# First norm by plain centrings and variances, and the channel attention's squares, norms and gate in another order

**Profiler page.** The page is one execution under the profiler, slowest core; times in us unless marked ns, Lnnn a source line. Parts: engine busy times, 40 slices in busy tenths (PEclk is TensorE's granted clock), DMA queues, the critical chain, the costliest instruction groups (busy, mean ns, idle before and its releaser), DMA issues.

```text
span 71.7 us, 2054 instructions; the slowest of 8 cores (70.7 to 71.7 us)
## 1 busy us (share of the span) xinstructions
PE 63.2 (88%) x878; PEld 35.9 (50%) x878; DVE 37.7 (53%) x106; ACT 42.4 (59%) x73; POOL 8.4 (12%) x20
## 2 busy tenths in 40 slices
PE   5966999999989998989988999998998899889550
PEld 2323756555776765636872655342524235388310
DVE  3610339994695405315955004633998992794040
ACT  3304793053543785567987805907978899427930
POOL 7105603007600070000000000000000000000000
PEclk9999999999999999999999999999999999999999
DMA  0979989100000000000000000000000000000002
GB/s 1 176 140 296 273 293 301 43 0 9 0 5 0 0 0 0 9 0 0 0 5 0 9 0 0 0 9 0 0 0 0 0 9 0 0 0 0 9 0 82
DMA packets 1449, 2.99 MB, mean 42 GB/s; under 512 B 288, under 2 KB 928, under 8 KB 1440
## 3 DMA queue, kind: packets, MB, share of 16 engines
q1 hardware_dynamic: 1296, 2.71, 14.4%
q10 hardware_dynamic: 144, 0.15, 0.6%
HBM read 2.71 MB, written 0.15 MB: 40 GB/s over the span
## 4 chain that ended last, share of the span: by engine, by line
PE 55%; ACT 16%; DVE 14%; DMA 6%; issue 4%; ACTq 1%; SPq 1%; DVEq 0%
PE ps L547 8%; DMA pack_x_sb<-pack_x 6%; PE ps L538 5%; PE ps L577 4%; PE ps L562 3%; PE ps L505 3%; PE ps L314 3%; ACT dt L782 3%; PE ps L556 3%; PE ps L373 2%; PE ps L528 2%; PE ps L637 2%; PE ps L325 2%; PE ps L431 2%; ACT L826 2%
## 5 line engine op out<-in xcount | busy, mean ns | idle before, releaser
L547 PE MATMUL ps<-x_tok,pack_d_sb 64*64 64x288 f32 x96 | 7.0, 412 | 0.1
L1027 DVE SCALAR_TENSOR_TENSOR yb<-xc,pack_c_sb,zs 128x576 f32<-128x576 f32 x4 | 3.2, 813 | 5.9 <-ACT xc L774 5.9
L314 PE MATMUL ps<-idle 128*128 128x128 f32 x40 | 6.0, 288 | 0.0
L314 PEld LDWEIGHTS ps<-idle 128*128 128x128 f32 x40 | 4.9, 191 | 1.6 <-issue 1.6
L547 PEld LDWEIGHTS ps<-x_tok,pack_d_sb 64*64 64x64 f32 x96 | 3.2, 132 | 3.5 <-issue 2.2
L774 ACT ACTIVATE xc<-ps,pack_c_sb 128x576 f32<-128x576 f32 x4 | 3.0, 740 | 3.3 <-PE ps L547 3.3
L373 PE MATMUL ps<-xa,pack_q_sb 128*32 128x288 f32 x36 | 4.8, 408 | 0.0
L373 PE MATMUL ps<-xb,pack_q_sb 128*32 128x288 f32 x36 | 4.8, 407 | 0.0
L782 ACT ACTIVATE dt<-ps,pack_c_sb 128x576 f32<-128x576 f32 x4 | 2.7, 736 | 2.5 <-PE ps L562 2.5
L321 PE MATMUL ps<-const-bfloat16-1.0 128*128 128x512 bf16 (+1 forms) x8 | 3.4, 598 | 0.8 <-PEq L1263 0.8
L538 PE MATMUL ps<-x_tok,pack_d_sb 32*64 32x288 f32 x96 | 3.7, 413 | 0.0
(11 more groups left out here) (216 smaller groups left out, 141.2 us busy)
## 6 DMA issues: line engine op xcount, KB each, us to landing
pack_r_sb<-pack_r SPq DMA_DIRECT2D x1, 966.5 KB, 8.2
pack_d_sb<-pack_d SPq DMA_DIRECT2D x1, 544.0 KB, 9.8
pack_c_sb<-pack_c SPq DMA_DIRECT2D x1, 373.5 KB, 10.7
pack_q_sb<-pack_q SPq DMA_DIRECT2D x1, 288.0 KB, 5.5
pack_b_sb<-pack_b SPq DMA_DIRECT2D x1, 154.5 KB, 4.4
pack_x_sb<-pack_x ACTq DMA_DIRECT2D x1, 144.0 KB, 2.7
pack_x_sb<-pack_x SPq DMA_DIRECT2D x1, 144.0 KB, 4.0
out<-fin SPq DMA_DIRECT2D x2, 72.0 KB, 1.6
```

Source lines behind the costliest of these rows:

```text
L314: mm(ps[:, b, 0:P], idle[:], idle[:], start=True, stop=True)
L547: last = mm(bank(2 * SLOT[d] + kind, HALF, part_rows(h)), w_conv[rows, k, block], window(d, k)[rows], start=(begins and k == 0), stop=(k = ...
L1027: v.scalar_tensor_tensor(out=yb[:, d], in0=xc[:, d], scalar=part("D"), in1=zs[:, d], op0=ALU.mult, op1=ALU.mult).then_inc(g_ready, 1)
```

**Timings so far.**

| | before |
|---|---|
| median of 2 runs, us | 74.31 (73.72 and 74.89) |
| the profiled execution: time, span of its slowest core, us | 73.59, 71.7 |
| granted TensorE clock, the 8 cores | 0.987 to 1.000 |
| busy PE, DVE, ACT, POOL, us | 63.2, 37.7, 42.4, 8.4 |
| PE busy from 5.20 to 11.90 us of the span | 6.05 of 6.70 |
| PE busy from 11.90 to 20.10 us | 7.91 of 8.20 |
| chain that ended last, share of the span | PE 55%, ACT 16%, DVE 14%, DMA 6%, issue 4% |
| second half of x landed, after its issue (SP) | 4.0 us |

**Computes.**

```python
x = gelu(ln2d(conv1x1(inp, p1_w, p1_b), n1_g, n1_b))     # the first norm, over 32 channels
x_cnn, attn_in = jnp.split(x, 2, axis=1)
x_cnn = gelu(dwconv3x3(x_cnn, dw_w, dw_b))
pooled = x_cnn.mean(axis=(2, 3), keepdims=True)
ch_ia = sigmoid(conv1x1(gelu(conv1x1(pooled, ci_w1, ci_b1)), ci_w2, ci_b2))   # the gate
# attention over channels, 8 heads of 2 channels
q, k, v = jnp.split(dwconv3x3(conv1x1(attn_in, qkv_w, qkv_b), qdw_w, qdw_b), 3, axis=1)
v = ch_ia * v                                  # then q, k, v as (b, head, 2, h*w)
q = q / jnp.maximum(jnp.linalg.norm(q, axis=-1, keepdims=True), 1e-12)
k = k / jnp.maximum(jnp.linalg.norm(k, axis=-1, keepdims=True), 1e-12)
attn = softmax(jnp.einsum('bhcn,bhdn->bhcd', q, k) * temp)
attn = jnp.einsum('bhcd,bhdn->bhcn', attn, v)
sp_ia = sigmoid(conv1x1(gelu(conv1x1(attn, si_w1, si_b1)), si_w2, si_b2))
x = gelu(conv1x1(concatenate([sp_ia * conv1x1(x_cnn, pc_w, pc_b), attn]), cat_w, cat_b))
# ... then a residual, a second norm, a gated feed-forward, a state-space block in four directions, and an MLP
```

**Change tried.** In the first norm, the products that put a quarter of the columns on each row block (16 matmuls of 144 columns, and 16 more for their variances), one square and one root over 576 columns are replaced by the two plain centrings, which now come first and are the only ones, and by a square, a variance, a root for each half. The bias matmuls of the convolutions no longer wait for tn, and the copy into xb of the fourth quarter is in two halves. The idle matmuls go from 6 to 5 and from 3 to 1 in this stretch, and one between the two parts of the concatenation's product is dropped.

In the attention, the copy of k into SBUF is dropped: ACT squares k, and DVE multiplies it, from its PSUM bank, the DVE after the ACT. The sums of both squares go through PE together after two taps of the CNN convolution, one clip and one power make all four norms, and the products' sums follow after the last CNN tap and the first of v. The norms are multiplied together before the scores. The gate's first layer stands ahead of v's second tap, its second layer ahead of v's third.

```diff
@@ -222,13 +224,6 @@
         CEN2D_BANKS = (4, 5)
-        N1_BANKS = (4, 5)
-        CROSS = PIX // R
-
-        def by_tile(t):
-
-            return t[:].rearrange("p (q n) -> p q n", q=R)
-
         CEN_BANKS, VAR_BANKS, F1A_PAIR, F1B_PAIR, F1A_BANK, F1B_BANK = (0, 1), (2, 3), (2, 3), (6, 7), 5, 4
@@ -246,7 +241,7 @@
         ZEROED = 7
-        WARM = (5, 1, 6, 3, 2, 6, 4, 3)
+        WARM = (5, 1, 5, 1, 2, 6, 4, 3)
         RUN_UP = (7, 1)
@@ -327,31 +322,19 @@
             run_up(RUN_UP[1], 7, 256)
-            def plain_centring(c):
+            pe.wait_ge(p1_ready, 1)
+            for c in range(2):
+                pe.wait_ge(x_loaded[c], 16)
                 for r in range(R):
-                    last = mm(bank(N1_BANKS[c], HALF, Q4[r]), w_p1[Q4[r]], half(x_in, c)[Q4[r]], start=True, stop=True)
+                    last = mm(bank(CEN_BANKS[c], HALF, Q4[r]), w_p1[Q4[r]], half(x_in, c)[Q4[r]], start=True, stop=True)
                 last.then_inc(cen_ready, 1)
-
-            pe.wait_ge(p1_ready, 1)
-            for j in range(R):
-                if j % 2 == 0:
-                    pe.wait_ge(x_loaded[j // 2], 16)
-                for r in range(R):
-                    last = mm(ps[Q4[j], r, 0:CROSS], w_p1[Q4[r]], by_tile(x_in)[Q4[r], j], start=True, stop=True)
-            last.then_inc(crossed_in, 1)
-            plain_centring(0)
             pe.wait_ge(mean_ready, 1)
-            pe.wait_ge(sq_ready, 2)
-            for j in range(R):
-                for r in range(R):
-                    last = mm(ps[Q4[r], j, CROSS:2 * CROSS], mean32[Q4[j], Q4[j]], by_tile(sq)[Q4[j], r], start=True, stop=True)
-            last.then_inc(var_ready, 2)
-            plain_centring(1)
+            for c in range(2):
+                variance(LN_N1, c)
             pe.wait_ge(idle_ready, 1)
-            keep_warm(WARM[2], CONV_BANK[V])
-
-
-            pe.wait_ge(tn_ready, 2)
+            keep_warm(WARM[2], CONV_BANK[CNN])
+
+
             pe.wait_ge(bias_ready, 2)
@@ -376,7 +359,7 @@
             pe.wait_ge(left_ready, 2)
-            pe.wait_ge(xb_ready, 1)
+            pe.wait_ge(xb_ready, 2)
             pe.wait_ge(moved, 1)
@@ -384,24 +367,24 @@
             pe.wait_ge(cnn_ready, 1)
-            convolve(CNN, (0,))
+            convolve(CNN, (0, 1))
             pe.wait_ge(loaded["pack_r"], 16)
-            pe.wait_ge(squares_ready, 1)
-            narrow(SUMS_BANK, slice(0, 1), part("phase_sum"), sums[:, 0:1])
-            narrow(SUMS_BANK, slice(1, 2), part("phase_sum_swap"), sums[:, 0:1]).then_inc(q_sums_in, 1)
-            convolve(CNN, range(1, TAPS))
             pe.wait_ge(squares_ready, 2)
+            narrow(SUMS_BANK, slice(0, 2), part("phase_sum"), sums[:, 0:2])
+            narrow(SUMS_BANK, slice(2, 4), part("phase_sum_swap"), sums[:, 0:2]).then_inc(squares_in, 1)
+            convolve(CNN, (2,))
+            pe.wait_ge(qkv_ready, 3)
+            convolve(V, (0,))
             pe.wait_ge(dots_ready, 2)
-            pe.wait_ge(q_clipped, 1)
-            narrow(SUMS_BANK, slice(2, 5), part("phase_sum"), sums[:, 1:4])
-            narrow(SUMS_BANK, slice(5, 8), part("phase_sum_swap"), sums[:, 1:4][:, ::-1]).then_inc(sums_in, 1)
-            pe.wait_ge(qkv_ready, 3)
-            convolve(V, range(TAPS - 1))
+            pe.wait_ge(norms_clipped, 1)
+            narrow(SUMS_BANK, slice(4, 6), part("phase_sum"), sums[:, 2:4])
+            narrow(SUMS_BANK, slice(6, 8), part("phase_sum_swap"), sums[:, 2:4][:, ::-1]).then_inc(dots_in, 1)
             pe.wait_ge(cg_ready, 1)
             narrow(TINY_BANK, slice(0, 1), part("ci1"), pooled[:]).then_inc(ci1_in, 1)
-            convolve(V, (TAPS - 1,))
+            convolve(V, (1,))
             pe.wait_ge(ci_ready, 1)
             narrow(TINY_BANK, slice(1, 2), part("ci2"), ci_hidden[:]).then_inc(ci2_in, 1)
+            convolve(V, (2,))
             pe.wait_ge(loaded["pack_c"], 16)
@@ -435,7 +418,6 @@
             joined(w_mix[:, P:], vs, slice(0, HALF), True, False)
-            keep_warm(1, SI1_BANKS[0])
             for n in range(2):
@@ -698,11 +680,12 @@
             act.wait_ge(loaded["pack_a"], 16)
-            act.wait_ge(crossed_in, 1)
-            act.wait_ge(b_p1_ready, 1)
-            fn(by_tile(sq), ps[:, 0:R, 0:CROSS], ACT.Square, bias=b_p1[:]).then_inc(sq_ready, 2)
-            act.wait_ge(var_ready, 2)
-            fn(by_tile(rs), ps[:, 0:R, CROSS:2 * CROSS], ACT.Abs_reciprocal_sqrt, bias=part("eps_a")).then_inc(rs_ready, 2)
+            for c in range(2):
+                act.wait_ge(cen_ready, c + 1)
+                if c == 0:
+                    act.wait_ge(b_p1_ready, 1)
+                fn(half(sq, c), bank(CEN_BANKS[c]), ACT.Square, bias=b_p1[:]).then_inc(sq_ready, 1)
+            deviations(LN_N1, part("eps_a"))
             table(GELU)
@@ -715,8 +698,8 @@
             fn(junk[0][:], qs[:], ACT.Square, accum_out=sums[:, 0:1]).then_inc(squares_ready, 1)
-            act.wait_ge(ks_ready, 1)
-            fn(junk[1][:], ks[:], ACT.Square, accum_out=sums[:, 1:2]).then_inc(squares_ready, 1)
+            act.wait_ge(conv0_ready, 2)
+            fn(junk[1][:], bank(CONV_BANK[K]), ACT.Square, accum_out=sums[:, 1:2]).then_inc(squares_ready, 1)
             act.wait_ge(loaded["pack_r"], 16)
@@ -867,15 +850,14 @@
                 dve.wait_ge(rs_ready, c + 1)
-                dve.wait_ge(cen_ready, c + 1)
-                v.scalar_tensor_tensor(out=half(tn, c), in0=bank(N1_BANKS[c]), scalar=b_p1[:], in1=half(rs, c), op0=ALU.add,
+                v.scalar_tensor_tensor(out=half(tn, c), in0=bank(CEN_BANKS[c]), scalar=b_p1[:], in1=half(rs, c), op0=ALU.add,
                                        op1=ALU.mult).then_inc(tn_ready, 1)
...
                 v.tensor_copy(rows_of(xa, c)[0:P - C], rows_of(xb, c)[0:P - C]).then_inc(left_ready, 1)
-            dve.wait_ge(left_ready, 2)
-            v.tensor_copy(rows_of(xb)[Q4[0]], xa[Q4[0], 1:1 + H, 1:XP]).then_inc(xb_ready, 1)
+                dve.wait_ge(left_ready, c + 1)
+                v.tensor_copy(rows_of(xb, c)[Q4[0]], xa[Q4[0], 1 + HH * c:1 + HH * (c + 1), 1:XP]).then_inc(xb_ready, 1)
@@ -901,34 +883,30 @@
             dve.wait_ge(qswap_ready, 1)
-            dve.wait_ge(conv0_ready, 2)
-            v.tensor_copy(ks[:], bank(CONV_BANK[K])).then_inc(ks_ready, 1)
-            dve.wait_ge(ks_ready, 1)
+            dve.wait_ge(squares_ready, 2)
             for n, t in enumerate((qs, qswap)):
-                v.tensor_tensor_reduce(out=junk[2 + n][:], in0=t[:], in1=ks[:], scale=1.0, scalar=0.0, op0=ALU.mult,
+                v.tensor_tensor_reduce(out=junk[2 + n][:], in0=t[:], in1=bank(CONV_BANK[K]), scale=1.0, scalar=0.0, op0=ALU.mult,
                                        op1=ALU.add, accum_out=sums[:, 2 + n:3 + n]).then_inc(dots_ready, 1)
                 if n == 0:
-                    dve.wait_ge(q_sums_in, 1)
-                    v.tensor_scalar(q_norm[:], ps[:, SUMS_BANK, 0:2], EPS_NORM * EPS_NORM, None, ALU.max).then_inc(q_clipped, 1)
+                    dve.wait_ge(squares_in, 1)
+                    v.tensor_scalar(norms[:], ps[:, SUMS_BANK, 0:4], EPS_NORM * EPS_NORM, None, ALU.max).then_inc(norms_clipped, 1)
...
-                return t[:].unsqueeze(2).broadcast_to([P, 2, 2])
+                return t.unsqueeze(2).broadcast_to([P, 2, 2])
...
-                return t[:].unsqueeze(1).broadcast_to([P, 2, 2])
-
-            dve.wait_ge(sums_in, 1)
-            v.tensor_scalar(k_norm[:], ps[:, SUMS_BANK, 2:8:5], EPS_NORM * EPS_NORM, None, ALU.max).then_inc(k_clipped, 1)
-            dve.wait_ge(rq_ready, 1)
-            link(v.scalar_tensor_tensor(out=dots[:], in0=ps[:, SUMS_BANK, 3:7].rearrange("p (k r) -> p r k", k=2), scalar=part("temp"), in1=by_row(q_norm),
+                return t.unsqueeze(1).broadcast_to([P, 2, 2])
+
+            dve.wait_ge(norms_ready, 1)
+            link(v.scalar_tensor_tensor(out=by_norms[:], in0=by_row(norms[:, 0::2]), scalar=part("temp"), in1=by_key(norms[:, 1::2]),
                                         op0=ALU.mult, op1=ALU.mult))
-            dve.wait_ge(rk_ready, 1)
-            link(v.tensor_tensor(scores[:], dots[:], by_key(k_norm), ALU.mult))
+            dve.wait_ge(dots_in, 1)
+            link(v.tensor_tensor(scores[:], ps[:, SUMS_BANK, 4:8].rearrange("p (k r) -> p r k", k=2), by_norms[:], ALU.mult))
             link(v.tensor_tensor(peak[:], scores[:, :, 0], scores[:, :, 1], ALU.max))
-            v.tensor_tensor(below[:], scores[:], by_row(peak), ALU.subtract).then_inc(below_ready, 1)
+            v.tensor_tensor(below[:], scores[:], by_row(peak[:]), ALU.subtract).then_inc(below_ready, 1)
             dve.wait_ge(gate_ready, 1)
@@ -1111,10 +1089,8 @@
             pool.wait_ge(root_ready, 1)
-            pool.wait_ge(q_clipped, 1)
-            g.tensor_tensor(q_norm[:], q_norm[:], root[:], ALU.pow).then_inc(rq_ready, 1)
-            pool.wait_ge(k_clipped, 1)
-            g.tensor_tensor(k_norm[:], k_norm[:], root[:], ALU.pow).then_inc(rk_ready, 1)
```

(19 more changed lines are left out.)

**Outcome.** Change in run time: -1.8%.

The changed kernel takes 72.48 us (median of 9 runs, 72.14 to 72.67); the kernel before took 73.74 us (median of 8, 73.56 to 76.65) beside it. The ratio is 0.982, 95% interval 0.978 to 0.986: 1.3 us or 1.8% faster, and the interval does not tell whether it is more or less than 2%. All ratios are of fast runs alone, those in which no die was slowed and the time was not over 1.5% above the fastest, while medians are over all runs. In the profiled executions it is 72.59 against 73.59 us, with spans of the slowest core of 70.8 and 71.7 us. The granted clock is 0.994 to 1.000 over the cores.

The account below looks back on a forecast made before the run. The prediction took the kernel to be bound by one chain passing from engine to engine. Its terms of 0.4, 0.1 and 0.4 us sum to 0.9 us, from a level of 73.9 to 73.0 us, range 72.2 to 74.1.

Parts of the forecast that it names:

- the first norm in halves: First norm on ACT: half-width square and root save 0.48 us, PE's full-width variance and centring give 0.1 back; 0.4 us.
- the attention: First convolution to product with w_mix: no copy of k, one power for two, little room before PE's limit; 0.1 us.
- the idle matmul: Concatenation's product: the idle matmul lies on the chain with 0.42 us and goes, the gated CNN half being ready; 0.4 us.
- The rival: Convolutions: PE idle before the first tap, clock halves for two microseconds, costing 2, ending at 75.0 us; slower by over 2%: 0.06.

**Why the prediction was right in its sum and wrong in two of its terms.**

The prediction said 73.0 us, 0.9 us less than before, from three terms: 0.4 from the first norm in halves, 0.1 from the attention, 0.4 from the idle matmul. The time is 72.48 us. The traces show 0.9 us too, made of other parts: 0.39 from the idle matmul, about 0.3 from the attention, 0.21 from a place that the prediction had left as it was, and nothing that can be told from zero from the norm. That the sum agrees is luck: the norm's missing 0.4 us was made up by two gains that had been taken too small or not at all.

**The main cause** is that one long chain of PE, ACT and DVE lost three pieces, in three stretches, and nothing behind them gave any back. The idle matmul in the concatenation's product was worth 0.39 us (2.76 to 2.37 us from the product with w_mix to that with cm). The attention was worth 0.28 to 0.35 us (8.19-8.26 to 7.91 from the first convolution to the product with w_mix). The way from ACT's table load to the first convolution was worth 0.21 us (3.54 to 3.33). With the idle matmul alone taken out, the kernel took 73.12 us against 73.59; with the attention part alone, 73.20. All that follows takes 48.8 to 49.0 us before and 48.9 after.

**The idle matmul: right.** It was said to lie on the chain with 0.42 us, and to go whole, since the gated CNN half would be ready. The run with this edit alone got 0.38 us in that stretch.

**The norm in halves: wrong.** It was said to give 0.4 us: 0.48 less on ACT, 0.1 back for PE. That sum is the step that failed. The start of the table load, which ends the norm's part of ACT, was 7.84 us in the mean of the cores before and 7.82 after, and 8.34 and 8.28 on the slowest. ACT's steps did shrink from 0.74 to 0.50 us. But the plain centring takes PE longer than the crossed one, and by more than 0.1. On cores where PE ran at its full pace (0.40 us for an instruction of 288 columns; it is 0.68 on others, see the last section), 32 instructions of the crossed form took 0.53 us, and the 16 plain ones, with as many columns in all, 1.18. The fourth core of the kernel before and the first core of the changed kernel, neither of which had to wait for x:

```profile
4.03 0.53 PE L340 MATMUL ps<-pack_x_sb,w_p 32*32 32x144 f32 x32
4.89 0.74 ACT L703 ACTIVATE sq<-ps,b_p 128x576 f32<-128x576 f32 x1 [2.46 <-PE ps L340]
5.78 0.54 PE L347 MATMUL ps<-sq,mean 32*32 32x144 f32 x32 [0.58 <-ACT sq L703]
7.31 1.28 ACT L706 ACT_TABLE_LOAD   x1
```

```profile
4.05 1.18 PE L329 MATMUL ps<-pack_x_sb,w_p 32*32 32x288 f32 x16
4.88 0.93 ACT L687 ACTIVATE sq<-ps,b_p 128x288 f32<-128x288 f32 x2 [2.45 <-PE ps L329]
5.53 1.21 PE L320 MATMUL ps<-sq,mean 128*128 128x288 f32 x4 [0.29 <-ACT sq L687]
6.29 0.98 ACT L678 ACTIVATE rs<-ps,pack_a_sb 128x288 f32<-128x288 f32 x2 [0.47 <-PE ps L320]
7.29 1.28 ACT L689 ACT_TABLE_LOAD   x1
```

The table loads start at 7.31 and 7.29 us: the same. The crossed form spreads its products over all 16 pairs of a row block and a column block, the plain one uses only the four on the diagonal. The Trainium skill says, in "TensorEngine Tiling (Array Packing)", sections "Key Properties" and "32×32 Mode (16 tiles)", that the 16 tiles work independently of one another; the trace agrees, by those 0.53 against 1.18 us. The variances likewise: 0.54 us for 32 crossed instructions, 1.21 for the 4 plain ones over all 128 rows, partly in the shadow of ACT.

The step had been read from a core on which the second half of x landed late, at 5.20 us, and on such cores it is right. Here is that core of the kernel before, and the sixth core of the changed kernel with the copy of k put back, an edit that acts only behind the norm; PE has its full pace on both:

```profile
5.20 0.36 PE L340 MATMUL ps<-pack_x_sb,w_p 32*32 32x144 f32 x8 [0.62 <-DMA pack_x_sb<-pack_x]
...
8.34 1.28 ACT L706 ACT_TABLE_LOAD   x1
```

```profile
5.31 0.69 PE L329 MATMUL ps<-pack_x_sb,w_p 32*32 32x288 f32 x8 [0.20 <-DMA pack_x_sb<-pack_x]
6.07 0.50 ACT L687 ACTIVATE sq<-ps,b_p 128x288 f32<-128x288 f32 x1 [0.33 <-PE ps L329]
...
7.93 1.28 ACT L689 ACT_TABLE_LOAD   x1
```

From the landing of x to the table load it is 3.14 us in the crossed form and 2.62 in the plain one. Over all profiled executions that distance was 3.13 to 3.40 us on the ten crossed cores whose PE waited for x, and 2.61 to 3.18 on the seven plain ones. The plain form loses it again on cores where x is in time and PE at the slower pace: their table load starts at 8.13 to 8.18 us when all 16 instructions take 0.68, and in the crossed form, where at that pace an instruction of 144 columns takes 0.44 us and not 0.29, at 7.57 to 7.79. Since the slowest core sets the kernel's time, the two come out level: the latest table load of an execution was at 7.58 to 8.34 us with the old norm and at 8.05 to 8.28 with the plain one, the mean over the cores 7.48 to 7.84 and 7.62 to 7.82. With the old norm put back into the changed kernel, and the bias matmuls of k and v kept early, the kernel took 72.38 us, ratio to before 0.984 (0.976 to 0.993), where the changed one took 72.48; the interval is wide, and the traces carry the finding.

**What the prediction did not see: the 0.21 us behind the table load.** It carried the start of the norm over to the convolutions as it was. In fact two things ended close together there: the copy into xb, and PE's idle and bias matmuls, which waited for tn. With xb in halves alone, the stretch stayed at 3.54 us, PE being busy with idle matmuls until the tap. In the changed kernel with the whole old norm put back, halves kept and the bias matmuls behind tn again, it stayed at 3.54 too. With the halves and the early bias matmuls together it is 3.33, and PE now waits for xb. The early bias matmuls without the halves were not run; an estimate from the trace of before is 0.1 us, as xb was complete there at 11.60 us, in the changed kernel PE begins 0.17 us behind xb, and the first convolution of before began at 11.88. The plain norm has a share in this, if any, by its banks: the old one keeps a centred half in the bank of q's bias until tn is made, so the changed kernel could move all the bias matmuls forward. Moving those of k and v, with three idle matmuls fewer, was enough: with the old norm and these two edits the stretch was 3.32 to 3.33 us.

**The attention: right in kind, too small.** It was said that PE's six weight matmuls, which end at 19.94 us, leave only 0.19 us of room ahead of the product at 20.13, so 0.1 to 0.2 could come out, and 0.1 was taken. The room was 0.28 to 0.35 us. PE starts a product before the busy time listed for the matmul ahead of it is over: in the changed kernel the weights' last matmuls are listed from 19.30 with 0.36 us and the product from 19.52. By that distance of 0.22 us the product of before, whose weights' last matmuls began at 19.58, could have begun at 19.80 and not at 20.13, an estimate of 0.33 us of room. So 7.91 us is what PE needs (it is busy for 7.73 of them, and was for 7.93 of 8.25 before), and the rest, which was waiting, went whole. The chain that ended last says the same: before, it ran over DVE from 11.52 to 16.61 us, with 0.47 us of it in the copy of k, and in the changed kernel it runs over PE from 11.61 to 16.39.

On which edit does the gain rest? Each was put back into the changed kernel by itself. With the gate's layers each one tap of v later the stretch stayed at 7.92, with v's first tap behind the products' sums it was 8.00, and with the copy of k 8.46 to 8.48, more than before the change, so the new order of the sums pays only with the copy gone. Without the copy DVE gains nothing directly: it waits 0.69 us for ACT's square of k, and the products start 3.82 us after the first convolution, where they started 3.81 after it before (15.43 less 11.61, and 15.69 less 11.88):

```profile
14.79 0.41 ACT L702 ACTIVATE junk<-ps 128x288 f32<-128x288 f32 x1 [0.36 <-PE ps L356]
15.43 0.46 DVE L888 CUSTOM_DVE_ANT_0 junk<-qs,ps 128x288 f32<-128x288 f32 x1 [0.69 <-ACT junk L702]
15.49 0.28 PE L348 MATMUL ps<-sums,pack_r_sb 128*32 128x2 f32 x13
15.89 0.16 DVE L892 TENSOR_SCALAR norms<-ps 128x4 f32<-128x4 f32 x1
```

What comes earlier is ACT's square, and with it the sums of both squares and the one power, which starts 4.59 us after the first convolution; the second of the two powers started 5.43 after it. The power over four columns takes 1.04 us and not 0.69, which eats part of that. How the 0.3 us divides between the single power and the rest is open: the power was not run by itself.

**The rival did not come.** It was that PE, idle before the first tap, would lose its clock and end at 75.0 us. PE does stand idle there for 0.77 us, and the granted clock stays at 1.00; a tap's matmul takes 0.41 to 0.44 us on both kernels:

```profile
11.61 0.44 PE L356 MATMUL ps<-xa,pack_q_sb 128*32 128x288 f32 x2 [0.77 <-DVE xb L860]
```

**What to carry to other kernels.**

Before halving a step on one engine, count what the new form costs the engine that feeds it: a small matmul product spread over all row and column blocks took half the time of the same columns on the diagonal blocks, and that ate a 0.48 us saving wherever the input was in time. Read such a saving on more than one core: it was real on the core with the late input, which was the one looked at, and absent or reversed on others. When two releasers end within a few tenths of a microsecond, removing one can show nothing, as the halves of xb alone did; cut both, or measure the pair. And matmuls that only keep an engine busy belong where it has to wait anyway; with work behind it already released, one cost 0.39 us of its listed 0.42.

**What the runs showed of the hardware that was not expected.**

At the start of the kernel the same matmul takes one of two times, and which one differs from core to core. The plain centring's 32x288 matmuls took 0.40 us each on the first core of the changed kernel and 0.68 on the fifth. All 16 of them took 1.18 us there and 2.14 here, with x landed in time on both, and the table load started at 7.29 against 8.14. The crossed form suffers less: 32 instructions in 0.74 us and a table load at 7.57 on the first core of the kernel before, 0.53 and 7.31 on its fourth. The granted clock reads 1.00, its level of 2.4 GHz, in this stretch of these cores. Yet ahead of them, PE's 512-column matmuls of the run-up, from the second on, stand 0.42 to 0.43 us apart on all 8 cores, which is 512 columns at 1.2 GHz, and the convolutions' matmuls of 288 columns take 0.41 to 0.44 us everywhere. By these durations the early step is one of the clock, though the clock row does not show it. The Trainium skill says, in "TensorE: Matmul & The Clock Gate", Part 1, that PE starts at 1.2 GHz and rises to 2.4 under work, at a moment that varies from run to run; the trace agrees in the spread over the cores.

GpSimd and VectorE got in each other's way. On all cores of the kernel before, the DVE pass over pack_r (128x384, halving it) starts within 0.2 us of a GpSimd product. Either DVE took 0.34 us and GpSimd 0.97 to 0.98, or DVE 0.64 to 0.73 and GpSimd 0.60 to 0.70:

```profile
11.76 0.97 POOL L1112 TENSOR_TENSOR pack_q_sb<-pack_q_sb,pack_b_sb 128x192 f32<-128x192 f32 x1 [2.50 <-DVE cnn_taps L884]
11.94 0.34 DVE L890 TENSOR_SCALAR pack_r_sb<-pack_r_sb 128x384 f32<-128x384 f32 x1
```

```profile
11.90 0.69 POOL L1112 TENSOR_TENSOR pack_q_sb<-pack_q_sb,pack_b_sb 128x192 f32<-128x192 f32 x1 [3.07 <-DVE cnn_taps L884]
12.08 0.73 DVE L890 TENSOR_SCALAR pack_r_sb<-pack_r_sb 128x384 f32<-128x384 f32 x1
```

The first pair is from the second core, the other from the third, of one execution. On every core of that execution one of the two engines paid for the other. On the first core of the changed kernel DVE started 0.47 us after GpSimd, and neither paid: 0.35 and 0.59 us. The stretch from the first convolution to the product with w_mix was 8.25 to 8.26 us before on the three cores whose DVE pass took 0.72 or 0.73 us and 8.19 to 8.20 on the others, so it cost the kernel at most 0.07 us.
